# Attention and two deformable convolutions: batch 1's normalization by halves of its queries, the first items inside the last attention steps, and one score issued ahead

## The edit

Batch 0's sums and spreads begin in the half step before the last. Batch 1's sums, reciprocal, spreads and projection are items split by halves of the queries (64 partitions each): the first half's sums and spreads run inside the last half step; its projection and the second half's sums run behind it (`BEHIND`); the second half's spreads and projection are in the first two chunks of pass 0. Each half has a reciprocal of its own. The offsets, the first y pairs and the first two sets of points also run inside the last half step. The PSUM banks of these items go by least recent use. The arena's layout is changed so that tents of pass 0 can be written while the last group's stacks are in use. In the last half step the first score of the next block goes in front of the value products.

```diff
+FIRST_PASS = ([("spr", 1, 1, 0), ("spr", 1, 1, 1)], [("far", 0, 0), ("far", 0, 1), ("proj", 1, 1)], [])
...
+    if t == 0 and r < 3:
+        items += FIRST_PASS[r]
...
-FIRST = [("conv", 0, 0), ("conv", 0, 1), ("y", 0, 0, 0), ("y", 0, 0, 1), ("yc", 0, 0), ("y", 0, 1, 0), ("y", 0, 1, 1),
-         ("far", 0, 0), ("far", 0, 1), ("py", 0, 0), ("px", 0, 0), ("py", 0, 1), ("px", 0, 1), ("py", 0, 2), ("px", 0, 2)]
-IN_STEP = 2
-POST_CUTS = (3, 4, 5, 7, 9, 10, 11)
+BESIDE = {
+    (0, 5): [("sum", 0, 0)],
+    (0, 7): [("spr", 0, 0, 0), ("spr", 0, 0, 1)],
+    (1, 0): [("spr", 0, 1, 0), ("spr", 0, 1, 1)],
+    (1, 1): [("proj", 0, 0), ("proj", 0, 1)],
+    (1, 2): [("sum", 1, 0)],
+    (1, 3): [("conv", 0, 0)],
+    (1, 4): [("conv", 0, 1)],
+    (1, 5): [("spr", 1, 0, 0), ("spr", 1, 0, 1)],
+    (1, 6): [("y", 0, 0, 0), ("y", 0, 0, 1), ("py", 0, 0)],
+    (1, 7): [("px", 0, 0)]}
+BEHIND = [("py", 0, 1), ("px", 0, 1), ("y", 0, 1, 0), ("y", 0, 1, 1),
+          ("py", 0, 2), ("px", 0, 2), ("yc", 0, 0), ("proj", 1, 0), ("sum", 1, 1)]
+FIRST = [item for place in sorted(BESIDE) for item in BESIDE[place]]
...
# ScalarE
+            for g in range(GROUPS - 1):
+                attend(g, range(2 * UNITS))
             act.wait_ge(place_ready, 1)
-            take(FIRST)
+            for n in range(2 * KT):
+                attend(GROUPS - 1, range(n * GROUP, (n + 1) * GROUP))
+                take(BESIDE.get((n // KT, n % KT), ()))
+            take_o(2 * GROUPS - 1)
+            take(BEHIND)
...
# VectorE: take()
+                    if kind == "sum":
+                        rows = slice(0, 128) if t == 0 else slice(64 * item[2], 64 * item[2] + 64)
+                        nc.vector.reciprocal(recip[rows, t, :], src[rows, :]).then_inc(work_dve, 1)
+                    elif kind == "spr":
+                        n = 4 * t + 2 * item[3] + item[2]
+                        nc.vector.tensor_mul(o_all[:, n, :], o_all[:, n, :], src).then_inc(work_dve, 1)
+                    elif kind == "proj":
+                        cols = slice((2 * t + item[2]) * HALF, (2 * t + item[2] + 1) * HALF)
+                        nc.vector.scalar_tensor_tensor(out=x1[:, cols], in0=src, scalar=proj_b, in1=x1[:, cols],
+                                                       op0=ALU.add, op1=ALU.add).then_inc(work_dve, 1)
...
# VectorE: order
+            take(FIRST)
+            cut_tents(("py", 0, 0))
+            cut_tents(("px", 0, 0))
+            cut_tents(("py", 0, 1))
+            take(BEHIND[:3])
+            cut_tents(("px", 0, 1))
+            cut_tents(("py", 0, 2))
+            take(BEHIND[3:7])
+            cut_tents(("px", 0, 2))
             sample(0, 0)
             sample(0, 1)
+            take(BEHIND[7:])
             for t in range(PASSES):
                 one_pass(t)
...
# TensorE: step()
+                ahead = (g, half) == (GROUPS - 1, 1)
...
+                            if ahead and kt and j == 0:
+                                continue
                             score_unit(g, half, kt * GROUP + j)
...
+                    if ahead and kt + 1 < KT:
+                        score_unit(g, half, (kt + 1) * GROUP)
                     if kt:
                         pv_units(g, half, kt - 1)
...
+                        make(BESIDE.get((half, kt), ()))
...
# TensorE: make()
+                    if kind == "sum":
+                        places = range(4) if t == 0 else (2 * item[2], 2 * item[2] + 1)
+                        pe.wait_ge(o_taken, 4 * t + (6 if t == 0 else 5 + item[2]))
+                        for i in places:
+                            mm = nc.tensor.matmul(ps[32 * i:32 * i + 32, bank, :], pick, o_all[:, 4 * t + 2 * (i % 2) + i // 2, :],
+                                                  start=True, stop=True)
+                    elif kind == "spr":
+                        half, g = item[2:]
+                        pe.wait_ge(work_dve, TURN["sum", t, half if t else 0])
+                        rows = slice(64 * half, 64 * half + 64)
+                        mm = nc.tensor.matmul(into, spread[rows, 2 * half + g, :], recip[rows, t, :], start=True, stop=True)
+                    elif kind == "proj":
+                        pe.wait_ge(work_dve, TURN["spr", t, item[2], 1])
...
```

More of the change, by code:

```diff
@@ L77 @@
 O_BANK = 6
-SUMS_BANK = (2, 0)
-SPREAD_BANK = (3, 4, 5, 2, 1, 0, 1, 0)
-PROJ_BANK = (3, 4, 1, 0)
+TAIL_BANKS, END_BANKS = (2, 3, 4, 5), (2, 3, 4, 5, 6, 7)
 STEP = 16
@@ L118, in chunk @@
     return items
-FIRST = [("conv", 0, 0), ("conv", 0, 1), ("y", 0, 0, 0), ("y", 0, 0, 1), ("yc", 0, 0), ("y", 0, 1, 0), ("y", 0, 1, 1),
-         ("far", 0, 0), ("far", 0, 1), ("py", 0, 0), ("px", 0, 0), ("py", 0, 1), ("px", 0, 1), ("py", 0, 2), ("px", 0, 2)]
-IN_STEP = 2
-POST_CUTS = (3, 4, 5, 7, 9, 10, 11)
+BESIDE = {
[12 more added lines that the diff above has]
+FIRST = [item for place in sorted(BESIDE) for item in BESIDE[place]]
 CHUNKS = {(t, r): chunk(t, r) for t in range(PASSES) for r in range(KT)}
 LATE = [("gn", PASSES - 1, 0), ("gn", PASSES - 1, 1)]
-WORK = FIRST + [item for t in range(PASSES) for r in range(KT) for item in CHUNKS[t, r]] + LATE
+WORK = FIRST + BEHIND + [item for t in range(PASSES) for r in range(KT) for item in CHUNKS[t, r]] + LATE
 PLACE = {item: n for n, item in enumerate(WORK)}
@@ L140, in ring_places @@
 def ring_places():
-    bank_of, freed_by, user, at = {}, {}, {}, 0
-    for item in WORK:
+    bank_of, freed_by, user, at, used = {}, {}, {}, 0, {}
+    for n_item, item in enumerate(WORK):
         wide = 2 if item[0] in ("px", "py") else 1
-        if at + wide > RING:
-            at = 0
-        bank_of[item] = FIRST_BANK + at
-        freed_by[item] = {}
[L149 to L154, removed]
+        if n_item < len(FIRST) + len(BEHIND):
+            banks = TAIL_BANKS if n_item < len(FIRST) else END_BANKS
+            places = [bank for bank in banks if wide == 1 or bank % 2 == 0]
+            first = min(places, key=lambda bank: max(used.get(bank + n, -1 if bank < 6 else len(FIRST) - 2)
+                                                     for n in range(wide)))
+        else:
+            if at + wide > RING:
+                at = 0
+            first = FIRST_BANK + at
+            at = (at + wide) % RING
+        bank_of[item] = first
+        freed_by[item] = {}
+        for bank in range(first, first + wide):
+            if bank in user:
+                engine = emptied_by(user[bank])
+                freed_by[item][engine] = max(TURN[user[bank]], freed_by[item].get(engine, 0))
+            user[bank] = item
+            used[bank] = n_item
     return bank_of, freed_by
 BANK, FREED_BY = ring_places()
+ON_BANK_2 = [item for item in WORK if BANK[item] == 2]
 def layer_batch(t):
@@ L249, in program @@
         TX_WORDS = TX_AT[2] + PIX
+        LATE_AT = 22 * PIX
         arena = sb("arena", [128, 35 * PIX])
@@ L260, in program @@
         s_ring = carve(S_RING * S_SLOT)
[L261 to L264, removed]
+        ty_at, tx_at = [0, 0], [0, 0]
+        for n in range(2):
+            ty_at[n] = at[0]
+            carve(TY_WORDS)
+            tx_at[n] = at[0]
+            carve(TX_WORDS)
+            if n == 0:
+                carve(LATE_AT - at[0])
         accs = (acc0[:, :], carve(PIX))
@@ L273, in program @@
         at[0] = 0
-        q_stack = carve(GROUPS * GROUP * PIX // 2).bitcast(BF16)
-        k_stack = carve(GROUPS * GROUP * PIX // 2).bitcast(BF16)
+        early_q = carve((GROUPS - 1) * GROUP * PIX // 2).bitcast(BF16)
+        early_k = carve((GROUPS - 1) * GROUP * PIX // 2).bitcast(BF16)
         v_all = carve(BATCH * KT * HEADS * 32).rearrange("p (b t h e) -> p b t h e", b=BATCH, t=KT, h=HEADS)
         bv_sb = acc0[:, 0:CH]
+        parts = carve(4 * 3 * PIX // 2).bitcast(BF16).rearrange("p (u s n) -> p u s n", u=4, s=3)
+        late_q = carve(GROUP * PIX // 2).bitcast(BF16)
+        late_k = carve(GROUP * PIX // 2).bitcast(BF16)
+        q_stack, k_stack = [[early[:, g * GROUP * PIX:(g + 1) * GROUP * PIX] for g in range(GROUPS - 1)] + [last]
+                            for early, last in ((early_q, late_q), (early_k, late_k))]
         v_grp = carve(KT * GROUP * 32).rearrange("p (t j e) -> p t j e", t=KT, j=GROUP)
@@ L334, in ty_at_tile @@
         def ty_at_tile(t, g, r):
-            return ty_at + t % 2 * TY_WORDS + TY_AT[g] + r * SPAN_R[g] * WIDE_C[g]
+            return ty_at[t % 2] + TY_AT[g] + r * SPAN_R[g] * WIDE_C[g]
         def ty_rows(t, g, r):
@@ L344, in tx_cols @@
         def tx_cols(t, g, c):
-            start = tx_at + t % 2 * TX_WORDS + TX_AT[g]
+            start = tx_at[t % 2] + TX_AT[g]
             if g == 2:
@@ L367, in col_tile, with head_cols @@
             return image[:, :, c * COLS:(c + 1) * COLS].rearrange("p (r s) w -> p r s w", s=ROWS)
-        def head_cols(g, j, start, n):
-            return bass.ds(g * (GROUP * PIX) + (j * PIX + start), n)
+        def head_cols(j, start, n):
+            return slice(j * PIX + start, j * PIX + start + n)
```

(116 more changed lines are left out.)

20 lines of the change are left out of this document (9 added, 11 removed).

## The computation

```python
# _L0: group norm, attention with 8 heads of 16 over 1024 pixels, projection, residual   (batch 2, 128 channels)
h = _group_norm(x, norm_gamma, norm_beta)
qkv = jnp.einsum('oc,bchw->bohw', qkv_w, h) + qkv_b[None, :, None, None]
...
attn = jax.nn.softmax(jnp.einsum('bhnd,bhmd->bhnm', q, k) * scale, axis=-1)
out = jnp.einsum('bhnm,bhmd->bhnd', attn, v)
...
x = x + jnp.einsum('oc,bchw->bohw', proj_w, out) + proj_b[None, :, None, None]
# _L1: twice a convolution for offsets, bilinear sampling at 9 taps, a product with w_dc, group norm, relu
dy1, dx1 = build_offset(conv2d(x, w_tm1, b_tm1), conv2d(x, w_tr1, b_tr1))
out = deform_conv(x, dy1, dx1, w_dc1)
out = jax.nn.relu(group_norm(out, g1, be1, GROUPS))
...
return jax.nn.relu(out + residual)
```

## Where the time went without the edit

| what | us |
|---|---|
| median of 3 runs | 490.76 |
| the profiled execution: its time, and its span | 487.01, 485.2 |
| TensorE, VectorE and ScalarE busy | 421.3, 339.4, 232.9 |
| TensorE busy in 250 to 255, 255 to 260, 260 to 270, 270 to 285 | 4.74, 2.38, 10.00, 7.14 |
| granted clock in 270 to 275, 275 to 280, 280 to 285, 285 to 290, 290 to 295 | 1.00, 0.60, 0.50, 0.53, 1.00 |
| VectorE's last maximum of attention done | 213.3 |
| last exponential done | 253.5 |
| ScalarE's tents (L668, L672, L674) | 267.68 to 281.3 |
| TensorE for three spreads (L1231, x6) | 2.84 |
| TensorE for the offsets of one half (L1250 and L1253) | 2.88 |

### Profiler output for the unedited kernel

One profiled execution on the slowest core, in us unless ns is written; L12 is line 12 of the kernel. 1 busy time (PEld: TensorE's weight loads), 2 busy tenths in 40 slices (PEclk: granted clock), 3 DMA queues, 4 the chain that ended last, 5 costly groups with the idle time before them and its releaser, 6 DMA issues.

```text
span 485.2 us, 7840 instructions
## 1 busy us (share of the span) xinstructions
PE 421.3 (87%) x3038; PEld 179.3 (37%) x3038; DVE 339.4 (70%) x477; ACT 232.9 (48%) x460; POOL 58.4 (12%) x114
## 2 busy tenths in 40 slices
PE   0757899998999999998997669989998999998990
PEld 0341012221122222222233255556655664565770
DVE  7677998886988899753346763767775686567723
ACT  1211058876787888786431921391318321840211
POOL 5130050540000000440000500000100000000000
PEclk9975579998999999999999859999999999998996
DMA  4299445770110000002000000000000000000101
GB/s 129 44 253 265 91 94 168 179 235 16 49 18 3 1 3 1 2 5 96 0 1 0 2 0 1 1 1 1 2 1 1 2 1 1 1 1 1 45 1 48
DMA packets 9562, 21.43 MB, mean 44 GB/s; under 512 B 3385, under 2 KB 5113, under 8 KB 8498
## 3 DMA queue, kind: packets, MB, share of 16 engines
q1 hardware_dynamic: 5650, 9.51, 7.7%
q0 software_dynamic: 2256, 7.57, 5.5%
q10 hardware_dynamic: 1616, 3.81, 2.7%
HBM read 13.41 MB, written 7.41 MB: 43 GB/s over the span
## 4 chain that ended last, share of the span: by engine, by line
PE 65%; DVE 18%; ACT 8%; DMA 5%; issue 2%; ACTq 1%; SPq 0%; DVEq 0%
PE ps L1342 15%; PE ps L1265 12%; DVE mx L810 11%; PE ps L1165 10%; PE ps L1176 9%; PE ps L1151 5%; PE ps L1250 4%; ACT arena L668 4%; DMA max_rows<-mxT 2%; PE ps L1273 2%; ACT arena L672 2%; PE ps L1231 2%; DMA arena<-k_rows 2%; DVE acc L851 1%; PE ps L1282 1%
## 5 line engine op out<-in xcount | busy, mean ns | idle before, releaser
L640 ACT ACTIVATE arena<-ps 128x512 f32<-128x512 f32 x256 | 137.8, 598 | 71.0 <-PE ps L1165 70.3
L810 DVE TENSOR_REDUCE mx<-ps 128x1 f32<-128x1024 f32 x128 | 149.7, 1217 | 22.3 <-PE ps L1158 19.3
L1342 PE MATMUL ps<-arena 128*128 128x140 f32 (+9 forms) x576 | 81.0, 296 | 6.7 <-DVE arena L988 6.7
L1165 PE MATMUL ps<-arena 98*128 98x512 bf16 x256 | 79.8, 395 | 5.8 <-ACT arena L640 3.2
L658 ACT COPY arena<-ps 128x512 f32<-128x512 f32 x32 | 18.7, 584 | 122.2 <-PE ps L1265 122.2
L1342 PEld LDWEIGHTS ps<-arena 128*128 128x128 f32 x576 | 70.3, 197 | 13.8 <-DVE arena L988 8.1
L1176 PE MATMUL ps<-arena 128*32 128x512 f32 x512 | 68.1, 604 | 0.1
L1265 PE MATMUL ps<-wdc_sb,flat 128*32 128x256 f32 x1024 | 64.5, 392 | 0.0
L1151 PE MATMUL ps<-arena 64*128 64x512 bf16 x128 | 47.9, 429 | 8.5 <-DVE mx L810 4.9
L1165 PEld LDWEIGHTS ps<-arena 98*128 98x128 bf16 x256 | 16.2, 98 | 80.0 <-ACT arena L640 64.8
L905 DVE COPY arena<-ps 128x512 f32<-128x512 f32 x32 | 22.1, 690 | 27.8 <-PE ps L1265 27.7
(11 more groups left out here) (139 smaller groups left out, 346.0 us busy)
## 6 DMA issues: line engine op xcount, KB each, us to landing
q_rows<-arena SPq DMA_DIRECT2D x12, 128.0 KB, 4.5
k_rows<-arena ACTq DMA_DIRECT2D x12, 128.0 KB, 5.2
arena<-q_rows SPq DMA_DIRECT2D x2, 768.0 KB, 5.7
arena<-k_rows ACTq DMA_DIRECT2D x2, 768.0 KB, 9.3
q_rows<-arena POOLq DMA_DIRECT2D x12, 128.0 KB, 3.5
arena<-q_rows POOLq DMA_DIRECT2D x2, 768.0 KB, 5.7
k_rows<-arena POOLq DMA_DIRECT2D x12, 128.0 KB, 4.8
arena<-k_rows POOLq DMA_DIRECT2D x2, 768.0 KB, 5.7
```

Of the source, the lines that this page charges most:

```text
L640: nc.scalar.activation(probs[:, u % PBUF, :], ps[:, SCORE_BANKS[(g * 2 * UNITS + u) % len(SCORE_BANKS)], :], ACT.Exp, scale=float(HD) ** - ...
L810: nc.vector.reduce_max(mx[:, i:i + 1], ps[:, buf:buf + 2, :], AX.XY).then_inc(max_taken, 1)
L1165: nc.tensor.matmul(ps[:, SCORE_BANKS[n % len(SCORE_BANKS)], :], k_stack[0:STACK + 2, head_cols(g, j, kt * 128, 128)], q_stack[0:STACK + 2, ...
L1342: last = nc.tensor.matmul(image[:, lo - ACC_BASE[k]:hi - ACC_BASE[k], a:z], weights, s, start=False, stop=False)
```

## On the chip

The kernel now needs 0.84% more time.

The changed kernel takes 492.78 us (median of 22 runs, 490.9 to 500.03) where the kernel before takes 491.0 us (median of 22, 484.72 to 494.97) beside it. The ratio is 1.0084, with a 95% interval of 1.0059 to 1.0109: about 4 us slower.

What follows compares the result with a forecast made beforehand. TensorE's in-order queue was taken as the path: 19.4 us saved less 9 added, about 10, less 6 to 6.5 in pass 0, net 4; with 2 to 3 from the clock, about 6 us faster: 484.5 us, range 477 to 490.

Steps and rivals of the forecast that it cites:

- the tail: Between the last value products and pass 0's first accumulation: moving its serial work away was to give 14 us.
- The last half step: Last half step of attention: about 6 us of work and up to 3 us waiting added, 3.4 and 2 us saved.
- 6 of work: In the last half step: batch 1's sums, two spreads, two y pairs and two point products add about 6 us of TensorE.
- 3 of waiting for a tent: In the last half step: the last block's exponentials wait up to 3 us for ScalarE's first tent.
- batch 0's reciprocal: Awaited by the last half step at 224.97 us; moved to where VectorE idles in the half step before, saving 3.4 us.
- the score issued ahead: In the last half step: hides some 0.3 us of exponential wait in each of seven blocks, saving 2 us.
- What pass 0 gives back: First to third accumulation: waiting for batch 1's second reciprocal, plus moved projection and far products, costs 6 to 6.5 us.
- a clock that stays up: Through the busier tail the clock was to stay up, giving 2 to 3 us more.
- its slower case: Tent stalls the last block, reciprocal stalls pass 0, half clock lasts longer: 494 us; slower by over 2% had chance 0.06.

## Review

### Why the prediction was wrong

The forecast was 6 us faster (484.5 us, range 477 to 490); the change came out about 4 us slower (492.78 us, ratio 1.0084). The main cause of that time is two waits of TensorE, whose queue sets the order around the change, and the half clock behind each. For the first, at the start of the last group of attention, the prediction had no term. For the second, in the first pass of the deformable convolution (pass 0), it had one, but without the half clock. In the traces they cost 6 us and some 7 us: with both taken out, and all else of the change kept, the time from GpSimd's last copy of values to the third accumulation of pass 0 was 91.2 us, where the kernel before has 95.7 and the changed kernel 103.4 and 104.4, and the kernel took 485.98 us (4 runs), ratio 0.98 (0.9674 to 0.9927) to the kernel before.

The traces tell which terms of the forecast failed. For that time it said 4 us less, before any gain of the clock; the two traces of the changed kernel have 7.7 and 8.7 us more. These 12 us are 6.0 and 6.6 us for the wait that had no term, 5.3 and 5.5 us for the last half step of attention, and 2 to 3 us for pass 0, less 1.6 to 2 us that the tail gave above its forecast.

- **The wait that was not seen.** The diff moves ScalarE's wait for GpSimd's position constants from behind attention to in front of the last group's exponentials. ScalarE stood there 6.08 us and TensorE 4.24 us, the granted clock then was 0.52 for 7 us, and the stretch from GpSimd's last copy of values to the last maxima grew from 14.2 to 20.2 and 20.8 us. The same line moved alone in the kernel before made the same stretch (20.4 us) and cost 0.56% (0.16 to 0.97), 2.7 us; its trace was 5.9 us longer. Moved back to just ahead of the first tents in the changed kernel, it made the stretch 14.2 us again and gave 5.6 us by the ratios to the kernel before (0.9969 against 1.0084), though its median, 493.11 us, was no lower. The line stood in the diff, and GpSimd's rows in the trace of before would have priced it: the last copy of values starts at 198.89 us, and the last constant is done 4.8 us later.

```profile
198.89 0.61 POOL L522 COPY arena<-arena 128x512 f32<-128x512 f32 x1 [42.99 <-PE ps L1176]
...
203.53 0.19 POOL L555 TENSOR_TENSOR place<-place 128x1 f32<-128x1 f32 x1
```

- **The last half step: too cheap.** Forecast at 3.6 us more (6 of work, 3 of waiting for a tent, less 3.4 for batch 0's reciprocal, which moves ahead, and 2 for the score issued ahead), the stretch from the last maxima to the last value products is 9 us more (41.5 to 50.4 and 50.7). The reciprocal had been credited with its length on the chain of waits, 3.37 us; but while it ran, TensorE went on with a block of attention, and stood for it only 1.08 us:

```profile
224.97 3.36 DVE L851 RECIPROCAL acc<-ps 128x512 f32<-128x512 f32 x1 [11.68 <-PE ps L1223]
...
226.24 1.06 PE L1176 MATMUL ps<-arena 128*32 128x512 f32 x8
228.39 1.13 PE L1231 MATMUL ps<-acc,cst_sb 128*128 128x512 f32 x2 [1.08 <-DVE acc L851]
```

That is 2.3 us of the miss, and the score's 2 us are as much again. The wait behind ScalarE's first tent was 3.44 us, as forecast within half a microsecond. Behind it TensorE ran at half clock: the value products of a block took 1.82 us where they take 0.99 at full clock, about 1 us in all (an estimate from the busy times of equal products in the traces). The windows of the whole stretch agree: TensorE's idle time rose from 3.7 to 6.0 us, its busy time from 37.8 to 44.4 and 44.6 us.

- **The score issued ahead: wrong.** It was to hide 2 us. There are three score banks, and a score needs the exponential three scores back. Before, TensorE issues three scores of a block and waits for the exponential of its first before the fourth. With the block's first score already issued, it issues the other three and then waits for the exponential of the second before it can issue the next block's first. TensorE stands 0.26 us in each block either way, and five blocks took 23.9 us with it and 23.9 us without.

- **What pass 0 gives back: right mechanism, wrong size.** The prediction said that pass 0 would wait for a reciprocal taken behind the samples of two tiles, and that this and the moved work would cost 6 to 6.5 us from the first to the third accumulation. It cost 8.5 to 9 us (11.7 to 20.3 and 20.7). Two terms were off, in opposite directions. The samples had been read to end 3.5 us after the first accumulation began, from a row that belongs to the next tile; they end 2.0 us after it, in the trace of before already, so the spreads could start 6.24 us after it and not 7.6. And spreads and y pairs behind the wait ran at half clock, 3.75 and 3.64 us in place of 1.98 and 1.93. The prediction had no half clock there: it counted on a clock that stays up (2 to 3 us gained) and gave the half clock only to its slower case. With the reciprocal's place changed alone the stretch was 12.9 us, and the kernel took 488.53 us, 1.5% less by the ratios than the changed kernel. That is only 1.2 us more than before, with the moved work in it, because before had its own half clock there: its first accumulation took 4.42 us, against 2.38.

- **The tail: right, and somewhat more.** Forecast to give 14 us, it gave 15.6 to 16 (28.2 to 12.6 and 12.2, from the last value products to the first accumulation).

In sum, by the first trace, 16 us given and 6.6, 9.1 and 8.9 us taken, 8.7 us net; 7.7 us by the second. The measured ratio says 4 us. The difference stays open: the traced run of before is one of its shorter ones (487.01 us, median 491.0), and no second trace of it shows where a usual run spends 4 us more. The stretch behind the third accumulation, which no edit touches, took 188.9 to 194.1 us in the traces of these kernels, so one pair of traces is not good to better than some 5 us in total here, while the stretches above repeat to 0.7 us between the two traces of the changed kernel.

### What to carry to other kernels

When a diff moves a wait in an in-order queue ahead of work that does not need it, look up in the trace when its producer ends, before anything else is summed: a wait belongs directly in front of its first reader. Price a wait of the bounding engine with the half clock that can follow it, not by its own length alone: here 1.8 to 2.5 us of waiting came with 3.5 us of slower matmuls. Credit the removal of a slow instruction with the time that the bounding engine stands for it, not with its length on the chain of waits: the reciprocal of 3.37 us had cost TensorE 1.08 us. And a slow VectorE instruction that TensorE needs (a reciprocal of 3.36 us) is to be queued where VectorE stands idle, ahead of work that is needed later.

### What the runs showed of the hardware

- A reciprocal of 512 values a partition took 3.36 us on VectorE for 64 partitions and 3.36 us for 128, while a copy of the same size out of PSUM took 0.69 us. So splitting it by partitions doubled its total cost. The Trainium skill, "VectorE: DVE Perf Modes", "Why `tensor_reduce` can't reduce along partition axis", has each partition lane as a pipeline of its own, fed along the free dimension; the two equal durations agree.
- The clock did not fall at the same places in every execution of one kernel. Between 140 and 150 us behind the third accumulation the granted clock of the changed kernel was 0.70 in its first trace and 1.00 in its second. The whole stretch behind the third accumulation, with the same products of TensorE in all eight traces, took between 188.9 and 194.1 us, and the times of the kernel before spread over 484.72 to 494.97 us.
- Three idle places of TensorE in the changed kernel (4.24 us at 203 us, 3.44 us at 265 us, and 1.7 and 2.5 us between 283 and 291 us) were each followed by matmuls at half clock; with the reciprocal taken earlier, so that the last of them was filled, the granted clock was 1.00 from 285 to 305 us. A short idle place was not always followed by it: behind the same wait of 1.69 us in front of the first accumulation, that accumulation took 4.42 us in the changed kernel's second trace and 2.38 us in the kernel without the score issued ahead.
